# The second layer's bias laid into PSUM by ScalarE instead of multiplied in by TensorE, in a graph network block

**Trace summary.** The page is one execution under the profiler, slowest core; times in us unless marked ns, Lnnn a source line. Parts: engine busy times, 40 slices in busy tenths (PEclk is TensorE's granted clock), DMA queues, the critical chain, the costliest instruction groups (busy, mean ns, idle before and its releaser), DMA issues. The chain is left out here.

```text
span 4933.6 us, 115249 instructions
## 1 busy us (share of the span) xinstructions
PE 4682.7 (95%) x35555; PEld 4427.9 (90%) x35555; DVE 4055.8 (82%) x5047; ACT 3264.3 (66%) x6486; POOL 3620.1 (73%) x3494
## 2 busy tenths in 40 slices
PE   7999999999999999999999999999999999998256
PEld 6999999999999999999999999999999999998144
DVE  5888888888888888888888888888888888886335
ACT  2576666677666667776666677666667766666136
POOL 3777777777777777777777777777777777775370
PEclk9999999999999999999999999999999999999578
DMA  8899999999999999999999999999999999997230
GB/s 218 195 217 218 215 215 219 216 216 216 218 216 216 217 217 216 216 218 216 215 218 216 217 215 219 215 216 217 216 217 217 218 215 214 219 217 158 93 79 27
DMA packets 679344, 1003.24 MB, mean 203 GB/s; under 512 B 105939, under 2 KB 364053, under 8 KB 679045
## 3 DMA queue, kind: packets, MB, share of 16 engines
q1 hardware_dynamic: 560740, 750.71, 68.3%
q0 software_dynamic: 112960, 242.16, 21.2%
q10 hardware_dynamic: 5600, 9.83, 0.7%
HBM read 823.43 MB, written 178.93 MB: 203 GB/s over the span
## 5 line engine op out<-in xcount | busy, mean ns | idle before, releaser
L838 PE MATMUL psum<-chi,zhi 128*128 128x256 f32 x7840 | 2190.7, 286 | 0.0
L545 POOL DMA_INDIRECT gq<-qtab,idxs x1568 | 1836.5, 1171 | 477.8 <-issue 477.5
L841 PE MATMUL psum<-clo,zhi 128*128 128x256 f32 x7840 | 2114.7, 279 | 0.0
L540 POOL DMA_INDIRECT gx<-in_xg,idxs x1568 | 1490.9, 951 | 464.7 <-issue 448.0
L840 PE MATMUL psum<-chi,zlo 128*128 128x256 f32 x6272 | 1747.6, 279 | 0.0
L696 DVE TENSOR_TENSOR z<-psum,shb 128x1536 f32<-128x1536 f32 (+1 forms) x784 | 1132.7, 1486 | 424.9 <-PE psum L810 424.9
L838 PEld LDWEIGHTS psum<-chi,zhi 128*128 128x128 f32 x7840 | 1472.7, 188 | 1.9 <-issue 1.9
L841 PEld LDWEIGHTS psum<-clo,zhi 128*128 128x128 f32 x7840 | 1471.8, 188 | 0.0
L840 PEld LDWEIGHTS psum<-chi,zlo 128*128 128x128 f32 x6272 | 1178.3, 188 | 2.0 <-issue 2.0
L619 ACT ACTIVATE ot<-psum 128x400 f32<-128x400 f32 x784 | 400.1, 510 | 940.5 <-PE psum L868 939.2
L590 ACT ACTIVATE zhi<-z 128x1536 fp32r<-128x1536 f32 (+1 forms) x784 | 1008.2, 1286 | 1.9 <-DVE z L696 1.9
(11 more groups left out here) (220 smaller groups left out, 6051.4 us busy)
## 6 DMA issues: line engine op xcount, KB each, us to landing
shb<-in_shT SPq DMA_DIRECT2D x392, 640.0 KB
shb<-in_shT SPq DMA_DIRECT2D x392, 512.0 KB
rows<-ot SPq DMA_DIRECT2D x392, 416.0 KB
e<-in_eT SPq DMA_DIRECT2D x392, 128.0 KB
drow<-rankd SPq DMA_DIRECT2D x392, 128.0 KB
gx<-in_xg,idxs POOLq DMA_INDIRECT x1568
gq<-qtab,idxs POOLq DMA_INDIRECT x1568
qtab<-qs ACTq DMA_DIRECT2D x25, 256.0 KB, 5.4
```

Source lines behind the costliest of these rows:

```text
L540: nc.gpsimd.indirect_dma_start(out=gx[:, s, k, :], out_offset=None, in_=xg[:, :], in_offset=bass.IndirectOffsetOnAxis(ap=ids[:, k:k + 1], ...
L545: nc.gpsimd.indirect_dma_start(out=gq[:, s, k, :], out_offset=None, in_=qtab[:, :], in_offset=bass.IndirectOffsetOnAxis(ap=ids[:, TC + k:T ...
L838: mm(tpb[:, k, :], zhi[:, s, j, e], chi[:, j, :], start=(j == 0), stop=False)
L841: last = mm(tpb[:, k, :], zhi[:, s, j, e], clo[:, j, :], start=False, stop=(j == ST - 1))
```

**Old kernel.**

| what | before |
|---|---|
| median of 3 runs | 4931.65 us (4928.43 to 4933.62) |
| the profiled execution, its span | 4933.6 us |
| TensorE products (PE) | 4682.7 us, 95% |
| TensorE weight loads (PEld, they overlap PE) | 4427.9 us, 90% |
| VectorE (DVE) | 4055.8 us, 82% |
| ScalarE (ACT) | 3264.3 us, 66% |
| GpSimd (POOL) | 3620.1 us, 73% |
| DMA engines, mean busy share from 1000 to 4000 us | 0.96 to 0.97, 216 to 217 GB/s |
| granted TensorE clock, 1000 to 4000 us | 1.00 |

**Task.**

```python
# per edge e: features a_e (64), harmonics sh_e (9), nodes src_e and dst_e
wk = relu(a @ k_w1 + k_b1) @ k_w2 + k_b2          # [E, 128]; wv likewise with v_*
k  = sum_s sh[:, s] * (x[dst] @ Cqk[:, s, :]) * wk  # wv and Cv give v
attn = einsum('ehd,ehd->eh', q[src], k)             # 8 heads of 16, q = x @ Wq
alpha = segment_softmax(attn, src)
out = x @ W_self + segment_sum(v * alpha, src) @ W_out
# then: normalization over nodes, residual, layernorm, a mean of edge features per
# destination through a three-layer MLP, residual, layernorm -> [12500, 64]
```

**Change tried.**

`ones` and `b2hl` go. The bias is brought to all 128 partitions and kept in the order of the weights (`b2w`). After the copy `ww` of chunk t, and after the rounding of z of chunk t+1, ScalarE writes `b2w` four times over into the two banks (`lay_bias`, 128 x 1024 float32). TensorE waits for that (`bias_laid`) in place of `ww_done`, and its twelve remaining second-layer products add onto what lies in the banks (`start=False`). Once, before the first step, two products are made into the banks with `start=True`.

```diff
@@ -152,8 +152,7 @@
         b1c = eb("b1c", [P, 1])
         w2hi = eb("w2hi", [P, KV], f32r)
         w2lo = eb("w2lo", [P, KV], f32r)
-        b2hl = eb("b2hl", [P, KV], f32r)
-        ones = eb("ones", [P, P], f32r)
+        b2w = eb("b2w", [P, KV])
         idx_all = eb("idx_all", [P, 2 * EC], i32)
         ndcol = eb("ndcol", [P, EC])
 
...
@@ -218,14 +214,12 @@
                     sp.dma_start(dT[:, :, :], dnow.rearrange("(b p e) -> p b e", b=BT, p=PT)).then_inc(tiles_in, 16)
                     sp.dma_start(tp[:, :], dbefore.rearrange("(b p e) -> p b e", b=BT, p=PT)[:, :, 0],
                                  allow_slow_non_contiguous=True).then_inc(tiles_in, 16)
-                    sp.wait_ge(w2_zero, 3)
+                    sp.wait_ge(w2_zero, 2)
                     sp.dma_start(w2[0:D, 0:O], Wk2).then_inc(weights_in, 16)
                     sp.dma_start(w2[D:P, O:KV], Wv2).then_inc(weights_in, 16)
                     sp.dma_start(w1[0:D, 0, :], W1).then_inc(weights_in, 16)
                     sp.dma_start(w1[D:P, 1, :], W1).then_inc(weights_in, 16)
-                    b2_row = b2.rearrange("(a o) k -> a (o k)", a=1)
-                    sp.dma_start(b2t[0:1, :], b2_row).then_inc(weights_in, 16)
-                    sp.dma_start(b2t[32:33, :], b2_row).then_inc(weights_in, 16)
+                    sp.dma_start(b2t[:, :], b2.rearrange("o k -> (o k)").partition_broadcast(P)).then_inc(weights_in, 16)
                     sp.dma_start(ctp[:, :, :], Ctp).then_inc(weights_in, 16)
                     consts = ((b1c[:, :], b1), (wout[:, :, :], Wout), (wself[:, :], Wself), (gb[:, :], gamma_beta),
                               (m0e[:, :], M0e), (m0x[:, :], M0x), (m1[:, :], M1), (m2[:, :], M2), (mb[:, :], mbias),
...
@@ -331,10 +318,10 @@
                     dve.wait_ge(neg_made, 1)
                     v.tensor_scalar(neg[:, :], same[:, :], 1.0, BIG, ALU.subtract, ALU.mult).then_inc(neg_made, 1)
 
-                    dve.wait_ge(weights_in, 16 * 7)
-                    v.tensor_copy(b2p[:, 0:O].rearrange("p (h d) -> p h d", h=H),
-                                  b2t[:, :].rearrange("p (d h k) -> p k h d", h=H, k=2)[:, 0, :, :]).then_inc(padded_made, 1)
-                    v.tensor_copy(b2p[:, O:KV], b2t[:, :].rearrange("p (o k) -> p k o", k=2)[:, 1, :]).then_inc(padded_made, 1)
+                    dve.wait_ge(weights_in, 16 * 6)
+                    v.tensor_copy(b2w[:, 0:O].rearrange("p (h d) -> p h d", h=H),
+                                  b2t[:, :].rearrange("p (d h k) -> p k h d", h=H, k=2)[:, 0, :, :])
+                    v.tensor_copy(b2w[:, O:KV], b2t[:, :].rearrange("p (o k) -> p k o", k=2)[:, 1, :])
                     by_head = lambda a: a.rearrange("p j (h d) -> p j h d", h=H)
                     to_head = lambda a: a.rearrange("p j (d h) -> p j h d", h=H)
                     v.tensor_copy(by_head(chi[:, :, 0:O]), to_head(ctp[:, :, 0:O])).then_inc(w_split, 1)
...
@@ -428,6 +411,7 @@
             z_done, zhi_done, zlo_done = sem("z_done"), sem("zhi_done"), sem("zlo_done")
             hid_done, hidhi_done, hidlo_done, ww_done, wkq_done = (
                 sem("hid_done"), sem("hidhi_done"), sem("hidlo_done"), sem("ww_done"), sem("wkq_done"))
+            w_opened, bias_laid = sem("w_opened"), sem("bias_laid")
             kq_done, vv_done, attn_done = sem("kq_done"), sem("vv_done"), sem("attn_done")
             et_full, et_done = sem("et_full"), sem("et_done")
             at_full, mf_done, mr_done, mt_full, mg_done, below_done = (
...
@@ -573,6 +557,10 @@
                         act.wait_ge(below_done, b.turn(GC) + 1)
                         k = b.r % GC * TC
                         f(rv[:, s, :, O + D:], below[:, b.r // GC % 2, k:k + TC, :], ACT.Exp).then_inc(p_done, 1)
+
+                    def lay_bias():
+
+                        f(wb, b2w[:, :].unsqueeze(1).broadcast_to([P, TC, KV]), ACT.Copy).then_inc(bias_laid, 1)
 
                     def edge_weights(t):
                         s = t.slot(2)
...
@@ -656,6 +644,9 @@
                             z_first_part(c, 0)
                             hidden_first_part(c)
                             z_first_part(c, 1)
+                        if t.there() and c.there():
+                            act.wait_ge(ww_done, t.value() + 1)
+                            lay_bias()
                         if b.there():
                             segments(b)
                         if c.there() and c.r % 2 == 1:
...
@@ -676,6 +667,8 @@
                             f(rslot[:, :], rowc[:, at], ACT.Copy, bias=SR / 2, scale=0.5).then_inc(row_slot, 1)
 
                     act.wait_ge(lastd_in, 16)
+                    act.wait_ge(w_opened, 1)
+                    lay_bias()
                     steps(act, step)
 
                 @block.vector
...
@@ -843,14 +836,13 @@
 
                     def edge_weights(c):
                         pe.wait_ge(hidlo_done, c.value() + 1)
-                        if c.old(1):
-                            pe.wait_ge(ww_done, c.value())
+                        pe.wait_ge(bias_laid, c.value() + 1)
+                        onto = dict(start=False, skip_group_check=True)
                         for k in range(TC):
                             e = slice(k * P, (k + 1) * P)
-                            mm(wb[:, k, :], ones[:, :], b2hl[:, :], start=True, stop=False)
-                            mm(wb[:, k, :], hidhi[:, e], w2hi[:, :], start=False, stop=False)
-                            mm(wb[:, k, :], hidlo[:, e], w2hi[:, :], start=False, stop=False)
-                            last = mm(wb[:, k, :], hidhi[:, e], w2lo[:, :], start=False, stop=True)
+                            mm(wb[:, k, :], hidhi[:, e], w2hi[:, :], stop=False, **onto)
+                            mm(wb[:, k, :], hidlo[:, e], w2hi[:, :], stop=False, **onto)
+                            last = mm(wb[:, k, :], hidhi[:, e], w2lo[:, :], stop=True, **onto)
                         last.then_inc(w_full, 1)
 
                     def sums(b, half):
...
@@ -895,6 +887,9 @@
                             pe.wait_ge(mr_done, g.turn(GC) + 1)
                             nc.tensor.transpose(sbank[:, P:2 * P], mr[:, :], idn[:, :]).then_inc(mt_full, 1)
 
+                    for b in (4, 5):
+                        last = mm(banks[b], w2hi[:, 0:P], chi[:, 0:2, :], start=True, stop=True)
+                    last.then_inc(w_opened, 1)
                     steps(pe, step)
 
         edges.close()
```

More of the change, by code:

```diff
@@ L178, in gnn_kernel @@
             b2t = ps("b2t", [P, KV])
-            b2p = ps("b2p", [P, KV])
-            b2h = ps("b2h", [P, KV], f32r)
-            onesf = ps("onesf", [P, P])
             xq = ps("xq", [D, G, CH])
@@ L204, in gnn_kernel @@
             w_split, neg_made, tables_stored, tiles_in = sem("w_split"), sem("neg_made"), sem("tables_stored"), sem("tiles_in")
-            padded_made, rank_made = sem("padded_made"), sem("rank_made")
+            rank_made = sem("rank_made")
             q_made, q_copied, first_found = sem("q_made"), sem("q_copied"), sem("first_found")
@@ L308, in _ @@
                     v.memset(w2[:, :], 0.0).then_inc(w2_zero, 1)
-                    v.memset(b2t[:, :], 0.0).then_inc(w2_zero, 1)
                     v.memset(w1[:, :, :], 0.0).then_inc(w2_zero, 1)
@@ L317, in _ @@
                                   wq[:, :].rearrange("p (d h) -> p h d", h=H)).then_inc(wq_made, 1)
-                    v.memset(onesf[:, :], 0.0).then_inc(padded_made, 1)
                     v.memset(epsc[:, :], EPS)
[L320 to L324, removed]
                     dve.wait_ge(nodes_made, 2)
@@ L344, in _ @@
                     v.tensor_copy(w2hv[:, :, O:KV], w2v[:, :, O:KV]).then_inc(w_split, 1)
[L345 to L348, removed]
+                    dve.wait_ge(w_split, 4)
                     v.tensor_tensor(by_head(clo[:, :, 0:O]), to_head(ctp[:, :, 0:O]), by_head(chi[:, :, 0:O].bitcast(fp32)), ALU.subtract)
@@ L352, in _ @@
                     v.tensor_tensor(w2lv[:, :, O:KV], w2v[:, :, O:KV], w2hv[:, :, O:KV].bitcast(fp32), ALU.subtract)
-                    v.tensor_tensor(b2hl[32:33, :], b2p[32:33, :], b2h[32:33, :].bitcast(fp32), ALU.subtract)
                     dve.wait_ge(tiles_in, 32)
```

**After the run.** Change in run time: +3.8%.

| | before | after |
|---|---|---|
| median of 4 runs | 4931.36 us (4928.43 to 4933.62) | 5120.23 us (5119.21 to 5120.98) |
| ratio to before, 95% interval | | 1.038 (1.0367 to 1.0392) |
| span of the profiled execution | 4933.6 us | 5118.6 us |

A forecast was written before the change was run, and what follows sets the result against it. The prediction took TensorE to set the pace before, and GpSimd after, at about 11.2 us a chunk. Of at most 183 us from TensorE it kept 392 x 0.17 = 67 us, forecasting 4865 us, range 4748 to 4945.

The forecast's parts named there:

- I charge nothing for it: ScalarE's added operation, 1.02 us a chunk in the edge stage, was taken to cost no time, with ScalarE about 75% busy.
- The step on TensorE: Edge stage: four products fewer a chunk save 0.47 us, over 392 chunks at most 183 us, which would give 4749 us.
- The step on GpSimd: Edge stage: GpSimd, with no free time on record, was expected to hold the chunk at about 11.2 us.
- The sum: Whole edge stage: 392 chunks times 0.17 us, 67 us saved, for a forecast of 4865 us.
- the stretching of its gathers: GpSimd's gathers of q average 1.17 us against 0.95 for x, 0.88 us a chunk; part was expected to stay.

**Why the prediction was wrong.**

The forecast was a gain of 66 us (4865 us, from 4748 to 4945 us); measured was a loss of 189 us (5120 us, ratio 1.038, 1.0367 to 1.0392).

**The main cause.** The change made the kernel slower because it moved and lengthened ScalarE's loop in its code, from 299 instructions at places 257 to 555 to 307 at places 269 to 575. (The places are counted in the built program.) ScalarE then stood still for 6.5 us on average at each of the 46 jumps back (301.7 us in all), while the instruction queue q14 moved 2.05 MB in place of 0.17 MB; TensorE waited with it. Shown in both directions: with 100 idle instructions ahead of the loop the changed kernel took 4924.3 us, 196 us less, and q14 was back at 0.17 MB; with 24 of them ahead of the loop the kernel before, which has no fill at all, took 5276.45 us, 343 us more, and q14 moved 2.06 MB. 24 in the changed kernel left the stops (5082.65 us), 100 in the kernel before changed nothing (4934.66 us).

That q14 moved 1.88 MB more in 46 turns, 41 KB and 5 packets a turn, and that at least two of them start inside each long stop of the changed kernel, says that code was fetched again and that ScalarE waited for it. The Trainium skill's page "Runtime: NRT & Kernel Launch", section "Instruction fetch mechanics", states that an engine such as ScalarE holds 32 KiB of instructions, refilled in blocks of 16 KiB (256 instructions), and that a taken branch to code outside these two blocks must fetch it before work goes on. By that rule a loop of about 300 instructions is free where it touches two blocks and stops where it touches three; the six kernels with the loop at six different places agree, and by that rule a border of blocks lies between places 556 and 576. The volume agrees in part: three blocks would be 49 KB a turn, and 41 KB were moved.

**The step that failed.** "I charge nothing for it", said of ScalarE's added operation. Its engine time was judged rightly: 1.03 us an operation, ScalarE 71% busy (74 to 76% in the three runs with the fill and without stops, 75% forecast), and TensorE never waited for the filled banks. What was not priced is the instruction stream. Nothing in the page before warned of it: with q14 at 22 packets it shows that the loop was free of fetches, but not how few places it was from the border. It is seen only by counting the instructions of the loop and of what stands ahead of it.

**The step on TensorE was right.** Twelve second-layer products a chunk in place of sixteen were to save 0.47 us a chunk, 183 us in all, down to 4749 us. With two of eight gathers of each chunk taken off GpSimd and no stops, the kernel took 4765.08 us, and TensorE ran without a gap in the edge stage from 1000 to 4000 us: 168 us of gain, 16 us short of the sum, at 10.95 us a chunk against 10.88.

**The step on GpSimd had the right cause and too small a size.** The forecast was that GpSimd, always occupied, would hold the chunk at 11.2 us, in place of 11.35, because part of the stretching of its gathers would go. (The sum put this at 67 us; 0.15 us a chunk is 59.) Next to none went. Without stops the gathers of q averaged 1.130 us and those of x 0.985 us, against 1.170 and 0.950 before: over a plain gather of 0.95 us that is 4 x (0.180 + 0.035) = 0.86 us a chunk, where it was 0.88. Nor is the stretch bound to the gathers of q, where the forecast saw it: in the kernel before with 100 idle instructions ahead of the loop those of q averaged 1.018 us and those of x 1.078 us, at the same time of the whole (4934.66 us). The chunk stayed at 11.33 us, and of TensorE's 0.47 us almost nothing was left: 4924.3 us, 0.2% faster than before. It was GpSimd and not the load of the DMA engines: with 384 KB a chunk less to move the DMA share fell from 0.98 to 0.80 and the kernel still took 4912.75 us; with two gathers less and the same bytes it took 4765.08 us at a share of 1.02 to 1.03. (That run also took a fifth of the bytes, 51 of 242 MB, off the gathers' own DMA queue; no run parts the two.) The stretched gathers end just behind a VectorE operation with two SBUF inputs; the Trainium skill's "GPSIMD Engine Reference", section "Specifications", names that kind of operation as one that contends with GpSimd for SBUF. The timelines fit this, but no run took such an operation away, so the origin of the stretch is argued, not shown.

**The sum.** TensorE's shorter work is worth 168 us (4933 to 4765 us). GpSimd takes back 159 of them (4765 to 4924 us). The stops cost 196 us on top (4924 to 5120 us). Measured against TensorE's own pace the stops cost 355 us: a turn of eight chunks took 95.1 us against 8 x 10.95 = 87.6 us, 7.5 us more. Of these TensorE stood still for 5.0 us (155.5 us in 31 waits; ScalarE's own stop is longer, 6.5 us), and its first 40 products after it took 2.3 us longer than without a stop. The kernel before paid the same with its loop moved: 343 us over 46 stops, 7.5 us each. Against GpSimd's pace they cost less: GpSimd goes on gathering while the others stand (six of its gathers start one behind another within the stop that ends at 2399.66 us).

Three things stay open: where exactly the border of the blocks lies, which the runs bound to 20 places; where the stretch of the gathers comes from; and why TensorE's waits for gathered x come bundled (23 waits of up to 4.6 us in 3000 us) at full DMA load, but small and often (73, up to 2.0 us) with less of it.

**What to carry to other kernels.**

An engine's loop has a length in instructions, and a place. Before adding instructions to a loop of about 300 of them, or ahead of it, count both; after it, look at the packets of the instruction queue and for idle time of the cause "issue" once a turn (both together: with less DMA load ScalarE also had 45 such waits of up to 1.5 us, at 21 packets). If they appear, move the loop before judging the change: here 100 idle instructions were worth 196 us.

An engine that shows no idle time is a candidate for the pacer, also where another is the plain bottleneck. Whether its slack is hidden in stretched operations must be tested by taking an operation away: two gathers of eight showed that a saving of 3.4% had been behind it.

**What the runs showed of the hardware that was not expected.**

- A jump back in ScalarE's loop stopped it for 6.0 to 6.8 us on average in the three kernels whose loop stood at places 269 to 575, 281 to 579 and 293 to 599, and did not stop it (q14 at 21 to 23 packets, no long "issue" idle time) at 257 to 555, 357 to 655 and 369 to 675.
- After being held for 5.4 us TensorE's products started 0.21 us apart for about 2.8 us, and the granted clock of that stretch of 12 us was 0.83: of its two levels, 2.4 and 1.2 GHz, that is the lower one for about 4.1 of the 12 us.
- The DMA engines at a busy share of 1.02 moved 224 GB/s, and TensorE ran without a gap at that load.
